# Unread matmuls at four waits of TensorE in a transformer layer with attention and LoRA experts on eight cores

## The chip, the cores and the metric

One Trainium2 chip, all 8 of its cores, in two dies of four. Time is device time in microseconds of the slowest core for one execution.

## What is computed

The input `x` is 4 x 1024 x 1024 in float32. Six modulation vectors per batch come from `silu(c) @ wmod`. The reference, cut to what matters:

```python
h = layernorm(x) * (1 + ca) + sa
q, k, v = heads(h @ Wq.T), heads(h @ Wk.T), heads(h @ Wv.T)      # 16 heads of 64
ctx = softmax(causal(q @ k.T) / 8) @ v
x = x + ga * (ctx @ Wo.T + bo)                                   # |ga| at least 0.25
h = layernorm(x) * (1 + cb) + sb
gates = softmax(top2(h @ gate_w.T + gate_b))                     # 8 experts
base = h @ W.T + b
x = x + gb * (base + sum(gates * (h @ lora_A.T) @ lora_B.T))     # LoRA experts of rank 16
```

## The kernel before

Two cores share a batch; each owns four of its eight row tiles of 128 (tiles alternate). Every large product is made of three single-pass float32r products of a high and a low part (hi x hi, hi x lo, lo x hi).

**Phase 1** (`attention_phase`) goes over eight pairs of heads. For each pair n there are 11 slots j. TensorE does in slot j, in this order: scores of unit j (`scores`, a unit is one head and one own row tile; units 0 to 7), transposes of the probabilities of unit j - 2 (`transposes`), in even slots from 4 on the product with V of a group of two units (`context`), and a share of the next pair's projections (`project`). In the last pair, n = 7, there is no next pair, and pieces of the output projection fill in by `OUT_PLAN`, from slot 5 on; they accumulate in `psX` (which phase 1 calls `psZ`), the first half of `psA` and the first half of `psB`. VectorE takes the row maximum (L842), divides by the row sum (L852, `Pb`), makes the low parts (L860) and sums the modulation weights (L903, `mod_acc`, from `late_w` loaded by SP's queue). ScalarE exponentiates (L691), makes high parts (L703) and copies `Wo_hi` (L825). GpSimd makes `Wo_lo` (L453). The engines run in written order and meet through semaphores; TensorE waits in `transposes(n, u)` for `norm_done` of unit u. The phase ends with a block end at which all engines wait for each other.

**Phase 2** (`feed_forward_phase`). TensorE does: the second half of the output projection of tile 1 (L1172, 24 matmuls), `gate_rows(0)` (L1185: four passes of a float32 product with ones, which spread `ga` over the partitions, from the diagonals that VectorE made at L1369 out of `g_abs`), the projection of tile 2 (48 matmuls), `gate_rows(1)`, then the projection of tile 3 with the transposes of tile 0's second norm between its matmuls, and `feed_forward(0)` to `feed_forward(3)`. Two waits in `output_projection(t)` for t of 2 and 3 matter: the low part of the context, and `po_free`, which `projection_bias` (L1382, `ob`) raises. `projection_bias(1)` waits for `o_done` of 2, that is for the projection of tile 2, because `ob` lies over the `c_hi` that this projection reads. VectorE's order is: `c_lo`, gate columns (L1360 to L1364), diagonals, a `Ww_lo` part, `projection_bias(0)`, the second diagonals, `gated_projection(0)` (L1392, L1395, L1398; it waits for `ga`), the statistics of the norm (L165 to L182), `normalize(0)`, a `Ww_lo` part, `residual(1)`. ScalarE's order: four `Ww_hi` (L1317), `gate_copy(0)` (L1285), four `Ww_hi`, `LB_hi`, `gate_copy(1)`. GpSimd follows with five of the eight `Ww_lo` (L1104) and `LB_lo` (L1155). `psH`, a whole bank, is first written by the transposes of the norm.

`warm_up` at the kernel's start issues eight matmuls whose result nobody reads; it is there before and after.

Of the kernel before, what the change touches and what calls it, by code (L numbers as in the profile page):

```python
# [25 lines left out]
P = 128  # L26
CORES = 8
B, S, E = 4, 1024, 1024
# [5 lines left out]
PAIRS = H // 2  # L34
NE, R = 8, 16
NAG = NE * R + NE
HALF = 512
# [13 lines left out]
UNITS = 2 * OWN  # L51
# [20 lines left out]
QUNIT, V0 = 0, 3  # L72
# [29 lines left out]
EARLY_RING = 8  # L102
NORM_ACT = 2
WARM_UP = 8
OWN_HALF, OTHER_HALF = range(2)


# [17 lines left out]
def parts_of(n, slot):  # L125

    if n == PAIRS - 2 and slot == SLOTS - 1:
        return [(n + 1, V0, 0, ZMM)]
    if n in (0, PAIRS - 1) and slot < 3:

        first = FIRST_V if n else ZMM
        return [(n, V0 + 1, 0, first)] if slot == 0 else [(n, V0 + 1, first, ZMM)] if slot == 1 and n else []
    return [(planned(n, unit), unit, sum(counts[:slot - first]), sum(counts[:slot - first + 1]))
            for unit, (first, counts) in PLAN.items()
            if 0 <= slot - first < len(counts) and planned(n, unit) is not None]
# [15 lines left out]
def zs_count(pair, unit):  # L151

    return pair * ZUNITS + unit + 1 - QK


def val(n, per, count):

    return n * per + count
# [26 lines left out]
def attention_phase(nc, x, c, wearly, wlate, wqkv, wo, w, lb, other_limit, mod_cols, identf, ones, ctxT, Wo, wo_at, ahead,  # L185
# [5 lines left out]
    with ExitStack() as ctx:  # L191
# [3 lines left out]
        def sem(name):  # L195
            return ctx.enter_context(nc.semaphore(name))
# [4 lines left out]
        Wo_hi, Wo_lo, Wo_in = Wo  # L201
# [13 lines left out]
        Qs, Qx, Ks = [], [], []  # L215
# [37 lines left out]
        def psum(name, shape):  # L253
            return ctx.enter_context(nc.psum_tensor(name, shape, F32))

        psA, psB, psX = banks
        psS = [psA, psB]
        psT = [psum("psT0", [P, HALF]), psum("psT1", [P, HALF])]
        psPV, psZ = psum("psPV", [P, HALF]), psX
# [20 lines left out]
        z_done, zs_done, qkhi_done, qklo_done, qx_done = (  # L280
            sem("z_done"), sem("zs_done"), sem("qkhi_done"), sem("qklo_done"), sem("qx_done"))
        vt_done, vhi_done, vlo_done = sem("vt_done"), sem("vhi_done"), sem("vlo_done")
        scores_done, max_done, exp_done, norm_done, rinv_done = (
            sem("scores_done"), sem("max_done"), sem("exp_done"), sem("norm_done"), sem("rinv_done"))
# [173 lines left out]
        def _(pe):  # L458
# [67 lines left out]
            def project(pair, unit, lo, hi):  # L526
                if lo == 0:
                    if pair:

                        pe.wait_ge(zs_done, zs_count(pair, unit - 1))  # L530
                    else:

                        pe.wait_ge(lnaff_done, len(FIRST_STEPS))
                    pe.wait_ge(w_ready, val(pair, 3, UNIT_OF[unit][0] + 1))
                for i in range(lo, hi):
                    weight, moving = projection_operands(unit, i // 3, i % 3)
                    out = psZ[:, :] if pair else first_bank[unit]
                    last = pe.matmul(out, weight, moving, start=i == 0, stop=i == ZMM - 1)  # L538
                if hi == ZMM:
                    last.then_inc(z_done, 1)  # L540

            def v_transposes(pair, half):
                pe.wait_ge(zs_done, zs_count(pair, V0 + half))

                if pair:
                    pe.wait_ge(ctx_done, val(pair, GROUPS, 0))
                    if pair % STEPS_PER_VECTOR == 0:
                        pe.wait_ge(late_copied, pair // STEPS_PER_VECTOR)
                if val(pair, 2, half):
                    pe.wait_ge(vlo_done, val(pair, 2, half))  # L550
                for i in range(4):
                    last = pe.transpose(psPV[:, i * P:(i + 1) * P], Zs[:, i * P:(i + 1) * P], identf[:, :])
                last.then_inc(vt_done, 1)

            def early_columns(group):

                pe.wait_ge(early_sum, KT * (group + 1))
                if group:

                    pe.wait_ge(mod_ready, 2 * group)  # L560
                for i in range(2 * len(MOD_GROUPS[group])):
                    last = pe.matmul(psPV[:, i:i + 1], early_acc[group][:, i * P:(i + 1) * P], ones[:, 0:1], start=True,
                                     stop=True)
                last.then_inc(early_cols, 1)
# [34 lines left out]
            def warm_up(count):  # L599

                for _ in range(count):
                    pe.matmul(psS[0][:, 0:HALF], W[0][:, 0, 0, :], W[0][:, 0, 0:HALF // P, :], start=True, stop=True)

            def late_columns(v):

                pe.wait_ge(late_acc, (v + 1) * KT)

                pe.wait_ge(ctx_done, val((v + 1) * STEPS_PER_VECTOR, GROUPS, 0 if v < len(LATE) - 1 else -1))
                for t in range(KT):
                    last = pe.matmul(psPV[:, t:t + 1], acc[:, t * P:(t + 1) * P], ones[:, 0:1], start=True, stop=True)  # L610
                last.then_inc(late_cols, 1)
# [26 lines left out]
            pe.wait_ge(w_ready, 1)  # L638
            warm_up(WARM_UP)
            early_columns(0)  # L640
# [8 lines left out]
            for n in range(PAIRS):  # L649
                for j in range(SLOTS):  # L650
                    parts = parts_of(n, j)
                    if j == 0:

                        pair, unit, lo, hi = parts[0]
                        covered = min(hi, LATER_COVER) if n else FIRST_COVER
                        project(pair, unit, lo, covered)
                        parts = [(pair, unit, covered, hi)] if covered < hi else []
                    if j < UNITS:
                        scores(n, j)
                    if j == 1:  # L660
                        v_transposes(n, 0)
                    if 2 <= j < UNITS + 2:
                        transposes(n, j - 2)
                    if j == 3:
                        v_transposes(n, 1)
                    if n == PAIRS - 1 and j == SLOTS - 2:
                        late_columns(len(LATE) - 1)
                    if j >= 4 and j % 2 == 0:
                        context(n, (j - 4) // 2)
                    if j == 0 and n and n % STEPS_PER_VECTOR == 0:  # L670
                        late_columns(n // STEPS_PER_VECTOR - 1)
                    for part in parts:
                        project(*part)
                    if n == PAIRS - 1:
                        for part in OUT_PLAN.get(j, ()):
                            output_projection(*part)
# [348 lines left out]
def feed_forward_phase(nc, x, mod_cols, identf, ones, ctxT, Wo, ahead, regions, banks, w, bo, bw, gate_b, out):  # L1025

    with ExitStack() as ctx:
# [6 lines left out]
        Wo_hi, Wo_lo, _ = Wo  # L1034
# [21 lines left out]
        def psum(name, shape):  # L1056
            return ctx.enter_context(nc.psum_tensor(name, shape, F32))
# [5 lines left out]
        psH = psum("psH", [P, 4, P])  # L1063

        def psO(t):

            if t == 0:
                return psX[:, :], psA[:, 0:HALF]
            return psF(t)[:, 0:HALF], psF(t)[:, HALF:E]
# [5 lines left out]
        c_his = [c_hi[:, 0], c_hi[:, 1], c_hi[:, 0], c_hi_third[:, :, :]]  # L1075
# [85 lines left out]
        def _(pe):  # L1161
            def output_projection(t, ks, halves=range(2)):
                if t >= 2 and 0 in ks:
                    pe.wait_ge(clo_done[t - 2], 1)

                    pe.wait_ge(po_free, t - 1)
                for k in ks:
                    hi = c_his[t][:, k, :]
                    operands = ((hi, Wo_hi), (hi, Wo_lo), (c_lo[:, t, k, :], Wo_hi))
                    for product, (tokens, weight) in enumerate(operands):  # L1170
                        for half in halves:
                            last = pe.matmul(psO(t)[half], tokens, weight[:, k, half * HALF:(half + 1) * HALF],  # L1172
                                             start=k == 0 and product == 0, stop=k == KT - 1 and product == 2)
                if KT - 1 in ks:
                    last.then_inc(o_done, 1)

            def gate_rows(i):

                pe.wait_ge(diag_done, (i + 1) * KT)
                if i:  # L1180

                    pe.wait_ge(ga_ready, 2)
                diag = (xn2, gb)[i]
                for half in range(2):
                    pe.matmul(psG[half][:, :], ones[:, :], diag[:, half * HALF:(half + 1) * HALF], start=True, stop=True  # L1185
                              ).then_inc(grow_done, 1)
# [72 lines left out]
            def output_projection_and_transposes(t):  # L1259
# [4 lines left out]
                norm_transposes(0, 1)  # L1264
                output_projection(t, range(4, KT))

            output_projection(1, range(KT), (1,))
            gate_rows(0)
            output_projection(2, range(KT))
            gate_rows(1)  # L1270
            output_projection_and_transposes(3)
# [373 lines left out]
```

## Time and profile before

| | |
|---|---|
| median of 3 runs | 586.41 us (585.32 to 586.83) |
| the profiled execution | 585.67 us |
| its span, on the slowest core (core 6) | 583.9 us; cores 574.3 to 583.9 |
| TensorE busy | 511.5 us (88%) |
| VectorE busy | 410.8 us (70%) |
| ScalarE busy | 245.9 us (42%) |
| GpSimd busy | 164.0 us (28%) |
| mean granted TensorE clock of the cores | 0.965 to 0.978 |

Times in the rows are us from the start of the span; a duration of one instruction may stand in ns. PE is TensorE, PEld its weight load, DVE is VectorE, ACT is ScalarE, POOL is GpSimd, SP the engine whose queue issues the DMAs. PEclk is the granted clock of TensorE as a share of 2.4 GHz. In brackets behind a row of a timeline stands how long the engine had been idle and which instruction ended that. Matmuls overlap in the records: a matmul's end is modelled, and the step between starts is what one costs in a stream.

### The profile page before, as it was taken

Reading aid. Unit: us, or ns where it says so; the run is one execution under the profiler, and the core shown is the slowest. Engines: PE = TensorE matmul, PEld = TensorE weight load, DVE = VectorE, ACT = ScalarE, POOL = GpSimd, SP = SyncE. Lnnn points to the kernel's source line nnn. Section 1 sums busy time; section 2 is a strip of 40 time slices with the busy share of each in tenths; the row PEclk is TensorE's granted clock in tenths of the full one; section 3 lists DMA queues with packets and bytes.
Section 4 is the critical chain, followed back from the end, with each engine's and each line's share of the span. In section 5 each row is a group of like instructions: output and inputs, shape, how many; then the busy total and the mean of one; then the engine's idle time right before and its main releaser. Section 6 shows DMA issues by size and latency. Waiting matters only on the chain. (4 is left out here: it accounts for less than half of the span.)

```text
span 583.9 us, 7414 instructions; the slowest of 8 cores (574.3 to 583.9 us)
## 1 busy us (share of the span) xinstructions
PE 511.5 (88%) x2712; PEld 425.2 (73%) x2712; DVE 410.8 (70%) x722; ACT 245.9 (42%) x474; POOL 164.0 (28%) x88
## 2 busy tenths in 40 slices
PE   0178986999999999999999999999967959699995
PEld 0166765887888887788787888888756847499995
DVE  4889648667865876875776776585397179878854
ACT  1327654444453553553364444445294144122220
POOL 1014672222221402502222222200059155100220
PEclk9999998999999999999999999999978988799998
DMA  7994044321422242142241231212098070110001
GB/s 210 339 345 150 1 116 172 86 84 48 118 99 73 73 144 74 73 145 74 73 140 41 90 110 54 72 38 72 8 326 296 1 221 14 37 36 2 37 36 73
DMA packets 16292, 61.34 MB, mean 105 GB/s; under 512 B 2304, under 2 KB 2688, under 8 KB 15232
## 3 DMA queue, kind: packets, MB, share of 16 engines
q1 hardware_dynamic: 16256, 60.87, 31.8%
q8 instruction: 22, 0.36, 0.3%
q14 instruction: 14, 0.11, 0.1%
HBM read 54.57 MB, written 2.10 MB: 97 GB/s over the span
## 5 line engine op out<-in xcount | busy, mean ns | idle before, releaser
L538 PE MATMUL psX<-hT_hi,W_hi 128*128 128x512 f32 x280 | 114.7, 409 | 0.7 <-ACT Zs L726 0.7
L538 PE MATMUL psX<-hT_hi,W_lo 128*128 128x512 f32 x280 | 110.2, 394 | 0.0
L538 PE MATMUL psX<-hT_lo,W_hi 128*128 128x512 f32 x280 | 110.2, 393 | 0.0
L433 POOL TENSOR_TENSOR W_hi<-W_in,ones 128x1024 fp32r<-128x1024 f32 x21 | 39.8, 1896 | 212.4 <-PE psX L538 207.1
L703 ACT ACTIVATE PT_hi<-psT 128x512 fp32r<-128x512 f32 (+1 forms) x96 | 47.1, 526 | 62.8 <-PE psT L503 62.3
L503 PE MATMUL psT<-identf,Pb 128*128 128x128 f32 x320 | 50.9, 287 | 14.7 <-DVE Pb L852 11.4
L860 DVE TENSOR_TENSOR PT_lo<-psT,PT_hi 128x512 fp32r<-128x512 f32 (+1 forms) x96 | 54.2, 591 | 10.9 <-ACT PT_hi L703 10.9
L538 PEld LDWEIGHTS psX<-hT_hi,W_lo 128*128 128x128 f32 x280 | 52.8, 188 | 11.2
L538 PEld LDWEIGHTS psX<-hT_hi,W_hi 128*128 128x128 f32 x280 | 53.1, 190 | 9.8 <-ACT Zs L726 1.1
L538 PEld LDWEIGHTS psX<-hT_lo,W_hi 128*128 128x128 f32 x280 | 53.1, 190 | 8.9
L842 DVE TENSOR_REDUCE negmax<-psB 128x1 f32<-128x512 f32 (+1 forms) x32 | 30.5, 954 | 36.9 <-PE psB L488 36.9
L503 PEld LDWEIGHTS psT<-identf,Pb 128*128 128x128 f32 x320 | 37.0, 146 | 25.2 <-DVE Pb L852 17.8
L852 DVE TENSOR_SCALAR Pb<-Pb,rinv 128x256 f32<-128x256 f32 (+1 forms) x64 | 53.0, 829 | 0.3
L438 POOL TENSOR_TENSOR W_lo<-W_in,W_hi 128x1024 fp32r<-128x1024 f32 x21 | 50.7, 2416 | 1.6
L522 PE MATMUL psPV<-PT_hi,Vs 128*128 128x256 f32 x192 | 48.8, 290 | 2.6 <-DVE Vs L887 2.5
L726 ACT ACTIVATE Zs<-psX 128x512 f32<-128x512 f32 x35 | 20.9, 598 | 63.9 <-PE psX L538 63.9
L523 PE MATMUL psPV<-PT_lo,Vs 128*128 128x256 f32 x192 | 46.5, 288 | 0.0
L522 PEld LDWEIGHTS psPV<-PT_hi,Vs 128*128 128x128 f32 x192 | 38.1, 198 | 5.5 <-issue 3.9
L903 DVE SCALAR_TENSOR_TENSOR mod_acc<-late_w,c_silu,mod_acc 128x1024 f32<-128x1024 f32 x28 | 39.8, 1423 | 2.4 <-DMA late_w<-in_wlate 2.3
L691 ACT ACTIVATE Pb<-psA,negmax 128x256 f32<-128x256 f32 (+1 forms) x32 | 22.1, 690 | 42.3 <-DVE negmax L842 42.3
L842 DVE TENSOR_REDUCE negmax<-psA 128x1 f32<-128x256 f32 (+1 forms) x32 | 21.7, 679 | 23.8 <-PE psA L488 23.8
L523 PEld LDWEIGHTS psPV<-PT_lo,Vs 128*128 128x128 f32 x192 | 38.3, 200 | 0.0
(262 smaller groups left out, 1049.3 us busy)
## 6 DMA issues: line engine op xcount, KB each, us to landing
late_w<-in_wlate SPq DMA_DIRECT2D x32, 512.0 KB, 5.1
W_in<-in_wqkv SPq DMA_DIRECT2D x23, 512.0 KB, 6.0
early_w<-in_wearly SPq DMA_DIRECT2D x16, 512.0 KB, 19.6
Ww_in<-in_w SPq DMA_DIRECT2D x4, 1160.0 KB, 16.5
xn<-in_x SPq DMA_DIRECT2D x8, 512.0 KB, 14.3
Qx<-Qs SPq DMA_DIRECT2D x16, 256.0 KB, 3.5
Wo_in<-in_wo SPq DMA_DIRECT2D x4, 1024.0 KB, 11.4
xt<-in_x SPq DMA_DIRECT2D x4, 512.0 KB, 10.4
```

What stands on the lines that cost most here:

```text
L433: pool.tensor_tensor(out=W[0][:, part, :, :], in0=W_in[:, n % 2, :, :], in1=ones[:, 0:1].rearrange("p (a b) -> p a b", a=1).broadcast_to([ ...
L438: pool.tensor_tensor(out=W[1][:, part, :, :], in0=W_in[:, n % 2, :, :], in1=W[0][:, part, :, :].bitcast(F32), op=ALU.subtract).then_inc(w_ ...
L503: last = pe.transpose(psT[i % 2][:, t * P:(t + 1) * P], Pb[:, u % 2, (k0 + t) * P:(k0 + t + 1) * P], identf[:, :])
L522: pe.matmul(psPV[:, q], v, hi[:, k, q], start=k == 0, stop=False)
L523: last = pe.matmul(psPV[:, q], v, lo[:, k, q], start=False, stop=k == tiles - 1)
L538: last = pe.matmul(out, weight, moving, start=i == 0, stop=i == ZMM - 1)
L691: act.activation(Pb[:, u % 2, 0:width], psS[u % 2][:, 0:width], ACT.Exp, bias=negmax[:, u:u + 1], accum_out=rowsum[:, u:u + 1]).then_inc(e ...
L703: act.activation(hi[:, k0:k0 + nk, q:q + P], psT[i % 2][:, 0:nk * P].rearrange("p (k q) -> p k q", q=P), ACT.Copy).then_inc(pthi_done, 1)
L842: dve.tensor_reduce(negmax[:, u:u + 1], psS[u % 2][:, 0:key_tiles(u) * P], AX.X, ALU.max, negate=True).then_inc(max_done, 1)
L852: dve.tensor_scalar(Pb[:, u % 2, 0:width], Pb[:, u % 2, 0:width], rinv[:, u:u + 1], None, ALU.mult).then_inc(norm_done, 1)
L860: dve.tensor_tensor(lo[:, k0:k0 + nk, q:q + P], psT[i % 2][:, 0:nk * P].rearrange("p (k q) -> p k q", q=P), hi[:, k0:k0 + nk, q:q + P].bit ...
L903: ins = dve.scalar_tensor_tensor(out=acc[:, :], in0=late_w[:, i % 2, :], scalar=c_silu[:, k:k + 1], in1=acc[:, :], op0=ALU.mult, op1=ALU.add)
```

## The change

Two new helpers, both called `keep_warm`, issue matmuls whose result is never read. In phase 1, pair 7, 10 of them stand in slot 4 between the scores of unit 4 and the transposes of unit 2, into `psZ` (behind a wait for the copy of the last V projection out of it), and 14 in slot 8 ahead of the transposes of unit 6, into the second half of `psA` (behind a wait for the exponential of unit 6). Their operands are `Qs[1]` and `Ks[1]`, 128x128 and 128x512. In phase 2, 24 stand ahead of `gate_rows(0)` and 20 between it and the projection of tile 2, both into `psH`, from `c_his[1]` and `Wo_hi`.

```diff
+KEEP_WARM = {4: 10, 8: 14}
+KEEP_WARM_GATES, KEEP_WARM_PROJECTION = 24, 20
...
+            def keep_warm(slot, count):
+
+                if slot < UNITS:
+                    pe.wait_ge(zs_done, zs_count(PAIRS - 1, V0 + 1))
+                    out = psZ[:, :]
+                else:
+                    pe.wait_ge(exp_done, val(PAIRS - 1, UNITS, UNITS - 1))
+                    out = psS[0][:, HALF:S]
+                for _ in range(count):
+                    pe.matmul(out, Qs[1][:, 0, 0:P], Ks[1][:, 0, 0:HALF], start=True, stop=True)
+
...
                     if j == 1:
                         v_transposes(n, 0)
+                    if n == PAIRS - 1 and j in KEEP_WARM:
+                        keep_warm(j, KEEP_WARM[j])
                     if 2 <= j < UNITS + 2:
                         transposes(n, j - 2)
...
+            def keep_warm(count):
+
+                for _ in range(count):
+                    pe.matmul(psH.rearrange("p a b -> p (a b)"), c_his[1][:, 0, :], Wo_hi[:, 0, 0:HALF], start=True,
+                              stop=True)
+
             output_projection(1, range(KT), (1,))
+            keep_warm(KEEP_WARM_GATES)
             gate_rows(0)
+            keep_warm(KEEP_WARM_PROJECTION)
             output_projection(2, range(KT))
             gate_rows(1)
             output_projection_and_transposes(3)
```

## Rows read from the trace of the kernel before

**Rows 1.** The view of all cores: span and mean granted TensorE clock.
```profile
core 2: 574.3 us, clock 0.975
core 4: 582.6 us, clock 0.970
core 6: 583.9 us, clock 0.974
```

**Rows 2.** Timeline of TensorE, core 6, pair 7: start, us, engine, line, operation.
```profile
428.08 1.54 PE L503 MATMUL psT<-identf,Pb 128*128 128x128 f32 x6 [2.58 <-DVE Pb L852]
...
437.55 0.41 PE L503 MATMUL psT<-identf,Pb 128*128 128x128 f32 x2 [1.63 <-DVE PT_lo L860]
...
443.14 0.40 PE L631 MATMUL psX<-Wo_hi,c_lo 128*128 128x512 f32 x1
447.68 1.54 PE L503 MATMUL psT<-identf,Pb 128*128 128x128 f32 x6 [4.14 <-DVE Pb L852]
```

**Rows 3.** Stretches, core 6: length, busy by engine (PE first), PEclk, DMA share, GB/s.
```profile
340.00:400.00 60.00, 59.41 (x335) 49.05 (x334) 41.97 (x69) 28.90 (x60) 11.21 (x6) 1.00 0.26 79
...
427.00:428.00 1.00, 0.00 (x0) 0.00 (x0) 1.00 (x2) 1.00 (x3) 0.61 (x1) 0.50 0.81 164
```

**Rows 4.** Timeline of TensorE, core 2: transposes of unit 6, first matmul of phase 2.
```profile
440.90 1.04 PE L503 MATMUL psT<-identf,Pb 128*128 128x128 f32 x6 [1.85 <-DVE Pb L852]
...
461.40 0.47 PE L1172 MATMUL psB<-Wo_hi,c_hi 128*128 128x512 f32 x1 [0.30 <-PEq L191]
```

**Rows 5.** Timeline of TensorE, core 4: pair 7, and the last projection.
```profile
437.23 0.41 PE L503 MATMUL psT<-identf,Pb 128*128 128x128 f32 x2 [2.20 <-DVE PT_lo L860]
...
502.88 1.19 PE L1172 MATMUL psB<-Wo_hi,c_hi_third 128*128 128x512 f32 x2 [4.83 <-DVE ob L1382]
```

**Rows 6.** Timeline of TensorE, core 6, phase 2 up to the last projection.
```profile
469.52 0.47 PE L1172 MATMUL psB<-Wo_hi,c_hi 128*128 128x512 f32 x1 [0.30 <-PEq L191]
...
470.06 0.39 PE L1172 MATMUL psB<-Wo_hi,c_lo 128*128 128x512 f32 x1
...
474.83 0.39 PE L1172 MATMUL psB<-Wo_hi,c_lo 128*128 128x512 f32 x1
481.29 3.78 PE L1185 MATMUL psG<-xn,ones 128*128 128x512 f32 x4 [6.07 <-DVE xn L1369]
...
495.83 1.88 PE L1185 MATMUL psG<-gb,ones 128*128 128x512 f32 x4
502.95 1.19 PE L1172 MATMUL psB<-Wo_hi,c_hi_third 128*128 128x512 f32 x2 [5.24 <-DVE ob L1382]
...
508.21 0.91 PE L1194 MATMUL psH<-identf,xn 128*128 128x128 f32 x4
```

**Rows 7.** Timeline of VectorE, core 6, pair 7: the last sum of modulation weights.
```profile
441.94 3.07 DVE L903 SCALAR_TENSOR_TENSOR mod_acc<-late_w,c_silu,mod_acc 128x1024 f32<-128x1024 f32 x1 [2.28 <-DMA late_w<-in_wlate]
```

**Rows 8.** Timeline of VectorE, core 6, from the gated projection to `ob`.
```profile
485.74 1.23 DVE L1392 TENSOR_TENSOR ob_first<-ob_first,ga 128x1024 f32<-128x1024 f32 x1 [0.26 <-ACT ga L1285]
487.00 1.23 DVE L1395 TENSOR_TENSOR xt<-xt,ob_first 128x1024 f32<-128x1024 f32 x1
...
490.92 2.54 DVE L168 TENSOR_TENSOR dm<-dm 128x4 f32<-128x4 f32 x1
...
496.95 1.44 DVE L178 SCALAR_TENSOR_TENSOR rtmp<-rstd,hvar 128x1 f32<-128x1 f32 x1
...
501.53 1.28 DVE L1382 TENSOR_TENSOR ob<-psB,bo_b 128x512 f32<-128x512 f32 x2
```

**Rows 9.** Timeline of ScalarE, core 6: second `ga` copy and what follows.
```profile
485.11 0.60 ACT L1285 ACTIVATE ga<-psG 128x512 f32<-128x512 f32 x1 [1.11 <-PE psG L1185]
485.60 4.35 ACT L1317 ACTIVATE Ww_hi<-Ww_in 128x1160 fp32r<-128x1160 f32 x4
```

**Rows 10.** Timeline of GpSimd, core 6: one `Wo_lo`, and the first `Ww_lo` behind `ga`.
```profile
443.89 3.32 POOL L453 TENSOR_TENSOR Wo_lo<-Wo_in,Wo_hi 128x1024 fp32r<-128x1024 f32 x1
...
487.90 2.88 POOL L1104 TENSOR_TENSOR Ww_lo<-Ww_in,Ww_hi 128x1160 fp32r<-128x1160 f32 x1 [8.61 <-ACT Ww_hi L1317]
```

## What the change was predicted to do

> **What bounds the kernel now.** I read the spans of the cores first. They run from 574.3 to 583.9 us, and core 6 sets the time [rows 1]. Then I read TensorE's timeline for every idle stretch from the last pair on. On core 6 there are six: 0.90, 2.58, 1.63 and 4.14 us inside pair 7, then 6.07 ahead of the gate rows and 5.24 ahead of the last projection [rows 2, 6]. Up to there TensorE is dense: between 340 and 400 us it is busy 59.41 of 60 us at a granted clock of 1.00, and all eight cores show 59.2 to 59.4 at 1.00 [rows 3].
>
> The reader is to see two things. First, the waits are ended by VectorE: its normalised probabilities, its gate diagonals, its `ob`. Second, after four of the waits (2.58, 4.14, 6.07, 5.24) the granted clock stands at 0.50, which is 1.2 instead of 2.4 GHz; ahead of 428.08 it does so already [rows 3], and the work behind them runs at half speed. All eight cores show 0.50 behind the 2.58, the 6.07 and the 5.24, and seven of eight behind the wait ahead of the last-but-one transposes. The change fills those four waits, so two questions matter: where TensorE's half speed is on the path to the end, and what an earlier TensorE sets off.
>
> **Place 1, slot 4 of pair 7, 10 matmuls.** A 128x512 matmul of this kind goes out every 0.227 us at full clock: 21 steps from 470.06 to 474.83 [rows 6]. Ten are 2.3 us in a wait of 2.58 [rows 2]: they fit. `psZ` has long been copied, so the added wait is met. Full speed from 428.08 makes the work behind it some 2.5 us quicker, but nothing takes that up. The next transposes start at 437.55, 9.47 after 428.08 [rows 2]. On core 4, where the clock came back sooner, they wait 2.20 instead of 1.63 and start at 437.23, 9.46 after its own 427.77 [rows 5]. Then VectorE waits 2.28 us for the DMA of `late_w` and runs L903 for 3.07 us [rows 7]. The transposes of slot 8 follow at 447.68, 10.13 after 437.55 on core 6 and 10.12 on core 4, though core 4 ran at half clock in between. I cost place 1 at 0. It also leaves a wait of 2.2 us at 435 us on every core. On the three cores that have that wait now (4, 5, 7) the clock fell behind it. On the five where it is 1.5 to 1.9 us it didn't.
>
> **Place 2, slot 8, 14 matmuls.** They start where TensorE's work ends, 443.14 plus a step, some 443.4 [rows 2]. They take 14 x 0.227 = 3.2 us, to 446.6, and 1.1 us of idle is left before 447.68. `exp_done` of unit 6 came at 439.9, so the wait costs nothing. Behind 447.68 TensorE has no idle until the end of the block, and every engine waits for it there. From these transposes to the next block takes 469.52 - 447.68 = 21.84 us on core 6 [rows 2, 6]. On core 2, the one core at full clock there, it takes 461.40 - 440.90 = 20.50 [rows 4]. The other cores have 21.8 to 23.2. Gain on core 6: 1.3 us, straight on the path. Should the clock fall in the 2.2 us wait of place 1, the 14 start up to 1.2 us later and give back up to 0.4.
>
> **Place 3, ahead of the gate rows, 24 matmuls.** They take 5.45 us in a wait of 6.07 [rows 6] and write `psH`, which nobody uses yet. They fit with 0.6 us to spare. The wait's end, 481.29, hangs on VectorE alone: it lies 11.77 after the block's start on core 6, and 11.75 to 11.78 on all eight. The gate rows take 3.78 us at half and 1.88 at full clock [rows 6]. What takes up those 1.9 us? VectorE waits for `ga` only 0.26 us [rows 8]; it is busy up to 485.48 with other work. So the gain is 0.26 there and no more. ScalarE though goes on behind its second `ga` copy at once: its four `Ww_hi` copies start at 485.60 [rows 9] and would start at 483.7. GpSimd starts its `Ww_lo` two copies later, at 487.90 [rows 10], and would start near 486.0.
>
> That is a collision. GpSimd's operations and VectorE's SBUF-to-SBUF ones exclude each other here. L168, on 128x4 elements, takes 2.54 us, and L178, on 128x1, takes 1.44, each up to the end of a GpSimd operation [rows 8]. L903 takes 3.07 us [rows 7], and the GpSimd operation beginning during it takes 3.32 [rows 10]. Today L1395 starts at 487.00 [rows 8], ahead of GpSimd's first, and slips through in 1.23 us. With GpSimd starting at 486.0, inside L1392 (485.5 to 486.7), L1395 is shut out until GpSimd's first ends at 489.25, and ends at 490.35 instead of 488.23. Now the rest in turn, with 2.5 us for a GpSimd operation behind its wait, as in L1104's first: 488.23, where L1395 ends, to 490.74 (487.90 + 2.84, the next one's start). GpSimd's second ends at 492.85, its third at 495.5, `LB_lo` at 497.85. L166, L168 and L169 get one gap each, at 492.9, 495.6 and 497.9, and L178 finds GpSimd done. The chain then reaches its first L182 at 499.0, against 498.4 now. Place 3 therefore costs 0.6 us at `ob`. If L1395 isn't shut out, L169 takes the gap at 496.5 and the chain is 0.9 us earlier. I take +0.6, the value L903's row supports, and keep -0.9 as the other end.
>
> The Trainium skill (page "SBUF — State Buffer", section "SBUF: two separate sides") says the pair of ports that VectorE and GpSimd share is an exclusive lock held for a whole instruction, and counts VectorE operations with two SBUF inputs among those that take it. L1395 has two. By that rule place 3 works against the change, as my sum has it; were only the small operations shut out, it would be the -0.9.
>
> **Place 4, between gate rows and the projection of tile 2, 20 matmuls.** They take 4.5 us ahead of real work that needs no wait. With G the start of the gate rows, they end at G + 1.9 + 4.5 = 6.4, the 48 matmuls of tile 2 take 10.9 to G + 17.3, and gate rows 1 take 1.9 to G + 19.2. What hides this is VectorE: `projection_bias(1)`, which needs that projection, starts at 501.53 = G + 20.2 [rows 8]. The cover is 2.7 us; without it every one of the 4.5 us would count. The last projection starts at 502.95 = G + 21.66 (21.67 to 21.71 on the others) [rows 6], with +0.6 at G + 22.3. So its wait shrinks from 5.2 to 3.1 us. Does the clock hold over 3.1? In the rows it held over 1.5 to 1.9 us and fell behind 2.20 and 2.58, so it more likely falls. It falls later, however. Core 4's came just ahead of its start and the half clock was over sooner: from the last projection to the end it took 582.6 - 502.88 = 79.7, core 6 583.9 - 502.95 = 80.95 [rows 1, 5, 6]. Cores 5 and 7 have 79.6 and 79.7, cores 1 and 2 80.0 and 79.5, cores 0 and 3 81.3 and 81.0. A full clock throughout would give 12 matmuls in 2.7 instead of 5.26 us [rows 6] and 0.3 on the transposes, so 2.8 in all, and the ScalarE and VectorE chain behind (transposes, `h2n`, `h_lo`) moves with it. For my case I take 0.7, halfway between core 6's own (0) and core 4's (1.3).
>
> **The sum.** On core 6: place 1 nothing, place 2 -1.3, place 3 +0.6, places 3 and 4 for the last projection -0.7. That is -1.4: a span of 582.5, and with 1.8 us around it (585.67 - 583.9) an execution of 584.3. The median of the runs, 586.41, is 0.74 above the profiled one. I predict 586.41 - 1.4 = **585.0 us**.
>
> **The rivals.**
> *B, the clock holds to the end of the projections.* L1395 is not shut out, the last projection starts 0.9 earlier, its wait is 1.6 us (G + 19.2 to G + 20.8), and the 2.8 come whole: -1.3 - 0.9 - 2.8 = -5.0, less 0.4 from place 2: 581.8. For it: TensorE's waits of 1.6 kept the clock. Against it: L903's row.
> *C, `ob` comes when it does today,* the two effects of place 3 cancelling: the wait is 2.5 us and the clock falls on some cores. -1.3 and -0.9: 584.2.
> *D, the unread matmuls don't hold the clock.* Then they fill idle time only. Place 4 still hides under its 2.7 us, and the time stays 586.4. Against it: the same form of matmul at L1172 brought the clock back from 0.50.
> *E, slower: more TensorE work lowers the granted clock of the dense stretches.* Place: everything from the last projection to the end, about 72 us of TensorE. Price: a clock of 0.90 there makes it 72 x 0.1 / 0.9 = 8.0 us longer, so 593.0. It decides from a loss of 3.2 us, that is a clock of 0.96. Against it: 1.00 on eight cores in 60 dense us [rows 3]. The Trainium skill (page "TensorE: Matmul & The Clock Gate", section "Seeing it yourself") warns of 13/16 of the clock once three cores of a die run dense matmuls; these rows disagree.
>
> **How the numbers follow.** My case 0.50, B 0.15, C 0.17, D 0.08, E 0.04, other losses (an overrun at place 2 or 3 while the clock is low) 0.06. A measurement of this kernel tells 0.3%, 1.76 us, from no change: 584.65 and 588.17 are the bounds. My case by itself spans 584.0 to 586.2, by where the clock falls on the core that ends last, and a quarter of it lies below 584.65. With B whole and 0.7 of C that makes faster 0.40, slower 0.08 (E and most of the rest), same 0.52. The range goes from 581.6, just under B's 581.8, to 587.0, D's 586.4 and the spread of the runs above it; outside stay E, the losses and the faster third of B, some 0.17.
>
> **What would show it.** Granted clock 1.00 behind 428, 447.7 and 481.3; block end to transposes 20.5 to 21.3 us; gate rows 1.9 us. L1395 near 3.6 us long and `ob` near G + 22.2 would prove the collision; L1395 at 1.23 us and `ob` at G + 20.8 would prove B. The last wait of TensorE, 3.1 or 1.6 us, and the clock behind it, decide the rest. I am wrong if `ob` moves otherwise, or if the clock holds over 3 us.

## The result, and the profile after

The changed kernel takes 583.92 us, the median of 11 runs, against 585.94 for the kernel before, also of 11. The ratio is 0.9965 with a 95% interval of 0.9954 to 0.9977. That is 2.05 us, with 1.3 to 2.7 as the ends. In two runs of the changed kernel (600.83 and 611.82 us) the cores of a die ran at a lower granted clock throughout, as runs of the kernel before do elsewhere too; the ratio leaves them out.

The profiled execution took 583.92 us. Its spans, from the view of all cores:

```profile
core 0: 581.2 us, clock 0.990
core 1: 582.1 us, clock 0.993
core 2: 580.4 us, clock 0.978
core 3: 578.7 us, clock 0.985
```

TensorE's timeline of core 0 around the four places (lines have moved: the transposes of pair 7 are now L505, the output projection L1187, the gate rows L1200, `ob` L1405):

```profile
436.65 0.42 PE L505 MATMUL psT<-identf,Pb 128*128 128x128 f32 x2 [2.21 <-DVE PT_lo L875]
...
443.90 3.35 PE L615 MATMUL psA<-Ks,Qs 128*128 128x512 f32 x14
447.09 0.82 PE L505 MATMUL psT<-identf,Pb 128*128 128x128 f32 x6
...
467.38 0.47 PE L1187 MATMUL psB<-Wo_hi,c_hi 128*128 128x512 f32 x1 [0.30 <-PEq L193]
479.24 1.98 PE L1200 MATMUL psG<-xn,ones 128*128 128x512 f32 x4 [0.73 <-DVE xn L1392]
501.42 0.89 PE L1187 MATMUL psB<-Wo_hi,c_hi_third 128*128 128x512 f32 x2 [3.04 <-DVE ob L1405]
```

Against [rows 2, 6] the reader is to see four things. The wait ahead of the last-but-one transposes is gone (4.15 on this core before; cores 1 and 7 keep 1.0). The one ahead of the gate rows is 0.73 instead of 6.07, and they take 1.98 us instead of 3.78. The one ahead of the last projection is 3.04 instead of 5.24. And the 2.21 at 436.65 is a wait that only three cores had before. Stretches of core 0: length, busy time of PE, PEld, DVE, ACT and POOL, PEclk, DMA:

```profile
438.24:439.24 1.00, 1.00 (x6) 1.00 (x6) 1.00 (x3) 1.00 (x3) 1.00 (x1) 0.50 0.88 258
450.00:470.00 20.00, 19.70 (x107) 16.66 (x107) 3.67 (x7) 4.41 (x7) 5.25 (x4) 1.00 0.08 19
480.00:497.00 17.00, 17.00 (x73) 13.41 (x72) 16.59 (x27) 6.39 (x7) 11.71 (x4) 1.00 0.00 2
502.42:503.42 1.00, 1.00 (x4) 0.72 (x4) 0.97 (x2) 0.00 (x0) 0.00 (x0) 0.50 0.00 0
506.00:576.00 70.00, 69.00 (x396) 66.20 (x394) 50.62 (x143) 17.64 (x44) 7.15 (x3) 1.00 0.08 31
```

The clock is at 1.00 from place 2 to the last projection. It is at 0.50 behind the 2.2 us wait (on six cores of eight) and behind the 3.0 us wait (on seven). VectorE and GpSimd of core 0, in the stretch where a collision was forecast:

```profile
483.35 1.22 DVE L1415 TENSOR_TENSOR ob_first<-ob_first,ga 128x1024 f32<-128x1024 f32 x1
484.60 3.61 DVE L1418 TENSOR_TENSOR xt<-xt,ob_first 128x1024 f32<-128x1024 f32 x1
...
490.89 2.54 DVE L170 TENSOR_TENSOR dm<-dm 128x4 f32<-128x4 f32 x1
493.47 2.32 DVE L171 SCALAR_TENSOR_TENSOR dm<-dm,st 128x4 f32<-128x4 f32 x1
...
496.64 0.22 DVE L180 SCALAR_TENSOR_TENSOR rtmp<-rstd,hvar 128x1 f32<-128x1 f32 x1
```
```profile
484.06 3.07 POOL L1119 TENSOR_TENSOR Ww_lo<-Ww_in,Ww_hi 128x1160 fp32r<-128x1160 f32 x1 [6.81 <-ACT Ww_hi L1340]
```

The addition of `x`, L1395 of before at 1.23 us [rows 8], takes 3.61. GpSimd began 0.54 us ahead of it, inside L1415, where in [rows 10] it began 0.90 behind it. L170 and L171 (L168 and L169 of before) end 14.2 and 16.6 us behind the start of the gate rows, and L180 finds GpSimd done, at 0.22 us.

The path, cut at five instructions that each core has (us, lowest to highest of the cores, from TensorE's timelines of the two profiled executions):

| stretch | before | after |
|---|---|---|
| transposes of unit 2 to those of unit 6 | 19.57 to 19.64 (core 2: 17.31) | 19.58 to 19.97 |
| those to the next block | 21.81 to 23.17 (core 2: 20.50) | 20.29 to 20.50 |
| block to gate rows | 11.75 to 11.78 | 11.85 to 11.88 |
| gate rows to last projection | 21.66 to 21.71 | 22.16 to 22.20 |
| last projection to the end | 79.45 to 81.32, mean 80.22 | 79.75 to 79.91 (core 1: 78.24), mean 79.62 |

By the means (before without core 2 in the first two rows) that is +0.17 - 1.81 + 0.10 + 0.49 - 0.60 = -1.65 us. These are two single executions; the 2.05 us is from all runs.

### The profile page after: what moved, and what is told of

Its sections match the earlier page's. It is cut to its first block and busy times, and to the rows that moved or that the text cites. A ratio compares the mean times of both kernels' runs of the same rounds, so it can differ in the third digit from the quotient of the medians.

```text
span 582.1 us, 7550 instructions; the slowest of 8 cores (578.7 to 582.1 us)
## 1 busy us (share of the span) xinstructions
PE 519.2 (89%) x2780; PEld 432.1 (74%) x2780; DVE 411.2 (71%) x722; ACT 245.5 (42%) x474; POOL 167.0 (29%) x88
## 5 line engine op out<-in xcount | busy, mean ns | idle before, releaser
L505 PE MATMUL psT<-identf,Pb 128*128 128x128 f32 x320 | 49.5, 281 | 13.3 <-DVE Pb L867 8.0
L867 DVE TENSOR_SCALAR Pb<-Pb,rinv 128x256 f32<-128x256 f32 (+1 forms) x64 | 54.3, 848 | 0.3
L505 PEld LDWEIGHTS psT<-identf,Pb 128*128 128x128 f32 x320 | 35.7, 142 | 23.8 <-DVE Pb L867 15.0
L524 PE MATMUL psPV<-PT_hi,Vs 128*128 128x256 f32 x192 | 46.8, 281 | 2.0 <-DVE Vs L902 1.8
L741 ACT ACTIVATE Zs<-psX 128x512 f32<-128x512 f32 x35 | 20.9, 598 | 62.2 <-PE psX L540 62.2
L525 PE MATMUL psPV<-PT_lo,Vs 128*128 128x256 f32 x192 | 44.6, 280 | 0.0
L524 PEld LDWEIGHTS psPV<-PT_hi,Vs 128*128 128x128 f32 x192 | 36.4, 190 | 5.0 <-issue 3.5
L706 ACT ACTIVATE Pb<-psB,negmax 128x512 f32<-128x512 f32 (+1 forms) x32 | 28.9, 904 | 19.8 <-DVE negmax L857 19.8
## 6 DMA issues: line engine op xcount, KB each, us to landing
early_w<-in_wearly SPq DMA_DIRECT2D x16, 512.0 KB, 16.6
Ww_in<-in_w SPq DMA_DIRECT2D x4, 1160.0 KB, 16.6
```

The costliest lines, as they stand in the source:

```text
L505: last = pe.transpose(psT[i % 2][:, t * P:(t + 1) * P], Pb[:, u % 2, (k0 + t) * P:(k0 + t + 1) * P], identf[:, :])
L524: pe.matmul(psPV[:, q], v, hi[:, k, q], start=k == 0, stop=False)
L525: last = pe.matmul(psPV[:, q], v, lo[:, k, q], start=False, stop=k == tiles - 1)
L706: act.activation(Pb[:, u % 2, 0:width], psS[u % 2][:, 0:width], ACT.Exp, bias=negmax[:, u:u + 1], accum_out=rowsum[:, u:u + 1]).then_inc(e ...
L867: dve.tensor_scalar(Pb[:, u % 2, 0:width], Pb[:, u % 2, 0:width], rinv[:, u:u + 1], None, ALU.mult).then_inc(norm_done, 1)
```

## The experiments

Each was timed in five rounds against the kernel before. My theory, M: place 2 brings the gain, place 1 nothing, place 3 loses by the collision of GpSimd with VectorE, place 4 is free because VectorE is late. Its rivals: half clock costs time wherever it stands, or places 3 and 4 bring it.

**e1, place 1 alone.**
```diff
-KEEP_WARM = {4: 10, 8: 14}
-KEEP_WARM_GATES, KEEP_WARM_PROJECTION = 24, 20
+KEEP_WARM = {4: 10}
+KEEP_WARM_GATES, KEEP_WARM_PROJECTION = 0, 0
```


> Only place 1 (10 unread matmuls in slot 4 of pair 7). Theory M (what TensorE gains at place 1 is taken up by waits on VectorE): time unchanged, within 0.3 us of the kernel before; the transposes of slot 4 start about 0.04 us later against the ones of slot 3, the wait ahead of unit 4's transposes becomes 2.2 us on all cores, the transposes of unit 6 start 19.6 us after those of unit 2 as before. Rival R (half speed costs time wherever it stands): about 2.5 us less work at half clock, so 1 to 2.5 us faster.

Measured: 1.0001 (0.9988 to 1.0013). Core 4, TensorE:

```profile
427.29 1.04 PE L505 MATMUL psT<-identf,Pb 128*128 128x128 f32 x6 [0.33 <-DVE Pb L867]
431.68 1.07 PE L505 MATMUL psT<-identf,Pb 128*128 128x128 f32 x8 [1.35 <-DVE PT_lo L875]
...
436.69 0.41 PE L505 MATMUL psT<-identf,Pb 128*128 128x128 f32 x2 [2.20 <-DVE PT_lo L875]
...
446.82 1.54 PE L505 MATMUL psT<-identf,Pb 128*128 128x128 f32 x6 [4.13 <-DVE Pb L867]
```

The transposes of unit 2 run at full clock (1.04 us instead of 1.54), and what they gain reappears as waits of 1.35 and 2.20 us. The transposes of unit 6 come 19.5 us after those of unit 2, on seven cores of eight (19.6 before). Place 1 is worth nothing, as M has it.

**e2, place 2 alone** (`KEEP_WARM = {8: 14}`, nothing in phase 2).

> Only place 2 (14 unread matmuls in slot 8 of pair 7). Theory M: transposes of unit 6 to the next block take 20.5 us instead of 21.8 to 23.2, the rest as before: 1.3 us faster, ratio 0.9978. Rival R2 (the waits of the block end move with other engines, not TensorE): unchanged.

Measured: 0.9974 (0.9959 to 0.9988), 1.5 us. Core 1:

```profile
441.57 3.36 PE L615 MATMUL psA<-Ks,Qs 128*128 128x512 f32 x14
...
445.92 1.04 PE L505 MATMUL psT<-identf,Pb 128*128 128x128 f32 x6 [0.99 <-DVE Pb L867]
...
466.39 0.47 PE L1187 MATMUL psB<-Wo_hi,c_hi 128*128 128x512 f32 x1 [0.30 <-PEq L193]
```

From 445.92 to 466.39 it is 20.47 us, and 20.29 to 20.51 on all cores. One place of the four gives most of what the change gives.

It is not free on every core. Core 2:

```profile
426.16 1.54 PE L505 MATMUL psT<-identf,Pb 128*128 128x128 f32 x6 [2.58 <-DVE Pb L867]
...
444.67 0.82 PE L505 MATMUL psT<-identf,Pb 128*128 128x128 f32 x6
```

On this core and on core 4 these transposes come 18.5 us behind those of unit 2. In all runs without place 2 the cores that are early there, as core 2 of the kernel before, have 17.3 to 17.5. There the wait is shorter (1.85 us [rows 4]), the clock held over it, and the 14 matmuls delay the transposes by some 1.2 us. These two cores end at 579.2 and 578.8 us, the last one at 583.1, so the time of the slowest core doesn't show it.

**e3, place 3 alone** (`KEEP_WARM = {}`, 24 and 0).

> Only place 3 (24 unread matmuls ahead of the gate rows, none behind them). Theory M (collision): gate rows 1.9 us instead of 3.8, VectorE's addition of x takes 3.6 us instead of 1.2 because GpSimd gets there first, the last projection starts 22.2 us after the gate rows instead of 21.7, its wait grows to about 7.5 us and the clock falls behind it: 0.5 us slower than before, ratio 1.001. Rival R (the gate rows are on the path): 1.9 us faster, ratio 0.997.

Measured: 1.0000 (0.9990 to 1.0010). Core 6, TensorE and VectorE:

```profile
481.31 1.98 PE L1200 MATMUL psG<-xn,ones 128*128 128x512 f32 x4 [0.75 <-DVE xn L1392]
484.08 0.70 PE L1187 MATMUL psA<-Wo_hi,c_hi 128*128 128x512 f32 x2 [0.79 <-DVE ob_first L1405]
...
503.43 1.19 PE L1187 MATMUL psB<-Wo_hi,c_hi_third 128*128 128x512 f32 x2 [6.46 <-DVE ob L1405]
```
```profile
486.67 3.61 DVE L1418 TENSOR_TENSOR xt<-xt,ob_first 128x1024 f32<-128x1024 f32 x1
```

For comparison the first matmuls of tile 2's projection in the kernel before, core 6:

```profile
484.08 1.46 PE L1172 MATMUL psA<-Wo_hi,c_hi 128*128 128x512 f32 x2
```

The gate rows at full speed bring no gain. The projection of tile 2 starts 2.77 us behind their start, and 2.79 in the kernel before: it writes `psA`, and has to wait until VectorE has read it into `ob_first`. Then 22.12 to 22.14 us to the last projection on all cores, and L1418 at 3.61, are the collision. The wait is 6.5 instead of the 7.5 that I expected, most of it because of these 0.79 us for `ob_first`. The 0.5 us loss itself is too small for this interval; the rows show it, the time doesn't.

**e4, places 3 and 4** (`KEEP_WARM = {}`).

> Places 3 and 4 (24 and 20), nothing in pair 7. Theory M: the last projection starts 22.2 us after the gate rows, its wait is 3.0 us, the clock falls on most cores but comes back after 3.5 us, so the stretch from there to the end is 79.8 us on nearly all cores instead of 79.5 to 81.3: with the 0.5 us lost before it, 0 to 0.8 us faster than before. Rival R3 (place 4 brings most of the gain of the whole change): 1.5 to 2 us faster.

Measured: 1.0000 (0.9983 to 1.0016). The wait is 3.03 to 3.06 us, as forecast. I had the clock fall on nearly all cores. It fell on four; on the others (1, 2, 5, 7) it held, and the last stretch is 78.05 to 78.29 us instead of 79.7 to 81.7. Core 3, which ends last in the profile, is one on which it fell, and no time is won. Places 3 and 4 together are worth nothing measurable.

**e5, 13 more unread matmuls in the wait that is left.**
```diff
+KEEP_WARM_LAST = 13
...
             gate_rows(1)
+            keep_warm(KEEP_WARM_LAST)
             output_projection_and_transposes(3)
```


> The change, and 13 more unread matmuls (3.0 us) in the wait that it leaves ahead of the last projection. Theory M: the clock stays at 1.00 there, the stretch from the last projection to the end is 78.2 us as on core 1 of the changed kernel instead of 79.8; start of that projection still 22.2 us after the gate rows, or up to 0.1 later. 1.6 us faster than the change, 3.6 us faster than before: ratio 0.994. Rival V (VectorE's chain behind the last projection is as late anyway): no faster than the change, ratio 0.9965.

Measured: a median of 582.79 us. The runs of the kernel before beside e5 to e8 scatter from 585.0 to 592.9 us, which makes these ratios wide: 0.9927 (0.9895 to 0.9959) here, 0.9918, 0.9901 and 0.9884 for e6, e7 and e8, each with some 0.004 either way. So e5 to e8 are read by their rows; their medians are set against the 583.92 us of the change, which come from other rounds and carry no interval. Core 7:

```profile
500.62 3.55 PE L1286 MATMUL psH<-Wo_hi,c_hi 128*128 128x512 f32 x13
504.24 0.70 PE L1188 MATMUL psB<-Wo_hi,c_hi_third 128*128 128x512 f32 x2
```

No core shows 0.50 behind it, and the last stretch is 77.99 to 78.35 us on all eight: the 1.6 us exist, and VectorE's chain follows. By medians 1.1 us of them arrive. That is an indication and no more.

**e6, GpSimd held back behind the addition of `x`.**
```diff
             for k in range(KT):
+                if k == 5:
+                    pool.wait_ge(x1_done, 1)
                 if k not in ON_DVE:
                     weight_lo(pool, k)
```


> The change, and GpSimd holds its third Ww_lo back until VectorE has issued and finished the addition of x (L1418 of the changed kernel). Theory M (collision): that addition is back at 1.23 us, GpSimd's operations end when they did before, the last projection starts 21.7 us after the gate rows instead of 22.2; its wait is 2.5 us; the clock falls on some cores. 0.5 us faster than the change, more on cores where the clock holds: ratio 0.995. Rival P (the 3.6 us are a memory effect of ScalarE or TensorE, not GpSimd's order): still 3.6 us and 22.2.

Measured: median 583.13 us. Core 7, VectorE:

```profile
484.85 1.23 DVE L1420 TENSOR_TENSOR xt<-xt,ob_first 128x1024 f32<-128x1024 f32 x1
...
487.62 1.25 DVE L168 SCALAR_TENSOR_TENSOR dm<-mean,st 128x4 f32<-128x4 f32 x1
...
488.97 2.54 DVE L170 TENSOR_TENSOR dm<-dm 128x4 f32<-128x4 f32 x1
...
495.00 1.50 DVE L180 SCALAR_TENSOR_TENSOR rtmp<-rstd,hvar 128x1 f32<-128x1 f32 x1
```
```profile
486.15 7.98 POOL L1119 TENSOR_TENSOR Ww_lo<-Ww_in,Ww_hi 128x1160 fp32r<-128x1160 f32 x3 [8.65 <-DVE xt L1420]
```

The addition is back at 1.23 us on all cores, GpSimd starts behind it, and the last projection 21.58 to 21.61 us behind the gate rows instead of 22.2. The order of GpSimd and VectorE was the cause, nothing else was changed. The wait is 2.42 to 2.47 us and the clock still falls behind it on seven cores (79.6 to 80.5 us for the last stretch; core 1 78.9).

**e7, GpSimd held back behind the norm of tile 0** (`xn_done` in place of `x1_done`).

> The change, and GpSimd holds its third Ww_lo back until VectorE has issued the normalised row of tile 0 (behind the statistics). Theory M: the statistics take 3 us instead of 8, VectorE reaches ob early and waits there for the projection of tile 2, which the 20 unread matmuls of place 4 delay to 17.4 us after the gate rows; the last projection starts 19.2 us after them, TensorE has no wait there and the clock holds. 3.0 + 1.6 us faster than the change if GpSimd, now ending 8 us later, still ends ahead of feed_forward(0): ratio 0.988. Rival L (GpSimd's later operations shut VectorE out behind ob instead): half of it is given back, ratio 0.992.

Measured: median 581.71 us. The last projection starts 18.9 us behind the gate rows on every core, without a wait, 3.3 us earlier than in the change. Half of that is given back, as rival L had it: the last stretch is 80.4 to 82.9 us. Core 4, VectorE:

```profile
498.08 3.17 DVE L1417 TENSOR_TENSOR ob<-ob,ga 128x1024 f32<-128x1024 f32 x1
501.28 3.30 DVE L1420 TENSOR_TENSOR xt<-xt,ob 128x1024 f32<-128x1024 f32 x1
```
```profile
491.14 9.02 POOL L1119 TENSOR_TENSOR Ww_lo<-Ww_in,Ww_hi 128x1160 fp32r<-128x1160 f32 x3 [13.84 <-DVE xn L1440]
```

Now GpSimd shuts out the same two operations of the next tile, and `feed_forward(0)` waits 1.95 us.

**e8, the same without place 4.**

> As the one before, without the 20 unread matmuls of place 4. Theory M: they are now on the path; the projection of tile 2 ends 12.9 us after the gate rows, the last projection starts 15 to 17 us after them (VectorE's Ww_lo part and GpSimd's operations decide), a wait under 2 us, the clock holds: 2 to 4.5 us faster than the kernel with place 4, ratio 0.981 to 0.985. Rival L: the chain behind is VectorE's and GpSimd's, and the time stays within 0.5 us of the kernel with place 4.

Measured: median 580.81 us. The last projection starts 15.37 to 15.41 us behind the gate rows on every core. So the 20 unread matmuls, free in the change, cost 3.5 us of the start as soon as VectorE isn't late. They take 4.5 us by themselves; without them the projection of tile 2 waits 0.79 us for `ob_first`, as in e3, and starts 2.77 us behind the start of the gate rows instead of 6.38. The last stretch grows to 81.7 to 84.7 us, with a wait of 3.45 us ahead of `feed_forward(0)` on core 1, half clock behind it, and L1420 again at 3.59. So much of it is given back: from the gate rows to the end it is 98.5 us in the mean and 100.3 in e7, and by medians e8 is 0.9 us ahead, where M had 2 to 4.5. My expectation missed here, and the time lies nearer to rival L.

**e9, and VectorE's order turned.**
```diff
             residual(1)
-            statistics(1)
-            normalize(1)
             for k in ON_DVE[2:]:
                 weight_lo(dve, k)
             norm_lo(0)
+            statistics(1)
+            normalize(1)
             residual(2)
```


> As e8 (GpSimd behind the norm of tile 0, no place 4), and VectorE makes its last two Ww_lo parts and the low part of tile 0's hidden rows ahead of the statistics of tile 1. Theory M (what e8 gave back was VectorE shut out behind ob, by which feed_forward(0) waited 3.5 us): that wait is 0 to 0.5 us, the clock holds throughout, last projection to end 79 us instead of 81.7 to 84.7: 2.5 to 4 us faster than e8. Rival W: the same time is lost one stage later (xa of tile 0 comes late): within 1 us of e8.

Measured, on a second chip, four runs: 577.29 us, ratio 0.9865 (0.9845 to 0.9884). Core 0:

```profile
503.06 0.62 PE L1189 MATMUL psB<-Wo_hi,c_lo 128*128 128x512 f32 x2
503.52 0.34 PE L1228 MATMUL psG<-Ww_hi,h_hi 128*128 128x384 f32 x1
```

`feed_forward(0)` (L1228) follows the projection without a gap. This is the fastest version, 6.2 us ahead of the change on the same chip. As e8 ran on the first chip, the two are compared by rows: from the gate rows to the end the cores take 96.1 us in the mean, and 98.5 in e8.

**e10, e9 without place 3; e11, e9 without any unread matmul.**

> As e9 without the 24 unread matmuls ahead of the gate rows. Theory M: with the collision gone, the projection of tile 2 is on the path to ob, and with it the gate rows at half clock: last projection 17.2 us after the gate rows instead of 15.4, 1.8 us slower than e9. Rival G (the gate rows are hidden in any order): same as e9.

> As e9 without any unread matmul. Theory M: 1.8 us (place 3) and 1.4 us (place 2) slower than e9, place 1 nothing: 3.2 us. Rival G: 1.4 us slower.

Measured: 579.22 us, 0.9885 (0.9868 to 0.9902), and 580.52 us, 0.9913 (0.9898 to 0.9928). The medians agree with M: 1.9 and 3.2 us above e9. The rows confirm only part, so this agreement is partly luck. From the gate rows to the end e9 has 95.4 to 96.8 us (mean 96.1), e10 96.1 to 98.2 (96.9), e11 96.2 to 97.2 (96.6), the change on this chip 100.3 to 101.4. Place 3 is thus worth 0.5 to 0.8 us here and not 1.8, and the intervals of e9 and e10 overlap. The last projection starts 14.8 to 16.7 us behind the gate rows in e9 (mean 16.0) and 15.9 to 17.8 in e10 (16.6), where I had 15.4 and 17.2. Two things make the difference small. Tile 2's projection starts 2.79 us behind the start of the gate rows in e10 and 2.2 to 2.8 in e9, where `ob_first` holds it for 0.3 to 0.4 us: the speed of the gate rows is hidden in this order as well, as rival G had it, and only what follows at half clock counts. And on die 0 e9 runs most of that projection at a granted clock of 0.81, of which the next run shows more.

**e12, the change itself on the second chip.**

> The changed kernel itself, on the same chip as e9 to e11, to compare with. Last projection 22.2 us after the gate rows, clock falls behind the 3.0 us wait on most cores; 2 us faster than before (0.9965), 5 to 7 us slower than e9 if theory M of e9 holds.

Measured: 583.50 us, 0.9959 (0.9946 to 0.9973). Stretches of core 0:

```profile
460.00:472.00 12.00, 11.70 (x60) 9.71 (x59) 4.23 (x5) 5.32 (x6) 2.98 (x3) 1.00 0.33 54
474.00:486.00 12.00, 12.00 (x42) 8.80 (x42) 11.83 (x25) 5.23 (x6) 4.79 (x3) 0.81 0.57 190
...
502.00:570.00 68.00, 67.80 (x387) 64.90 (x386) 51.57 (x146) 17.52 (x44) 7.17 (x3) 1.00 0.09 32
```
A stretch of core 5:
```profile
447.00:454.00 7.00, 7.00 (x39) 6.18 (x37) 2.42 (x6) 1.43 (x3) 4.40 (x2) 0.81 0.01 2
```
The last projection of core 0 and what stands ahead of it:
```profile
472.62 6.34 PE L1285 MATMUL psH<-Wo_hi,c_hi 128*128 128x512 f32 x24
478.94 2.39 PE L1200 MATMUL psG<-xn,ones 128*128 128x512 f32 x4
...
501.13 0.70 PE L1187 MATMUL psB<-Wo_hi,c_hi_third 128*128 128x512 f32 x2 [1.61 <-DVE ob L1405]
```

The granted clock is 0.81 here, neither 1.00 nor 0.50. The 24 unread matmuls take 6.34 us instead of 5.60 and the gate rows 2.39 instead of 1.98. The start 22.0 to 22.2 us behind the gate rows is as expected. The wait is not: it is 0.9 to 1.7 us, as TensorE was slower ahead of it, and the clock held behind it on all eight cores. That part of the expectation fell. On die 1 the 0.81 also stands between the transposes of unit 6 and the next block, where TensorE is on the path: this stretch takes 20.9 to 23.3 us there, and 20.3 to 20.5 on die 0.

## Why the prediction came out as it did

Forecast: 585.0 from a median of 586.41, 1.4 us less. Measured: 2.05 less, with the ends at 1.3 and 2.7. The median of 583.92 lies 1.1 us below the forecast, and 0.5 of that is the kernel before, which over 11 runs has 585.94 and not 586.41. I had given 0.52 to a time that can't be told from no change; the measured gain is clear of zero. The mechanism came as written at the places where a run tests it, with the exceptions below.

- **Place 1, nothing.** Shown by e1: 1.0001, the gain turned into waits of 1.35 and 2.20 us. The 2.2 us wait on every core came as written; the clock fell behind it on six of eight. One premise was too wide, that half clock in between changes nothing. In the kernel before, VectorE of core 7 ran L903 without a wait for its DMA and then waited for the scores of a TensorE at half clock:

```profile
438.55 1.23 DVE L842 TENSOR_REDUCE negmax<-psB 128x1 f32<-128x1024 f32 x1 [1.03 <-PE psB L488]
```

Its transposes of unit 6 came 19.57 us behind those of unit 2, those of core 2, at full clock there, 17.31. So where `late_w` is early, the 2.2 us wait that place 1 leaves can cost time. What it costs by itself no run shows.
- **Place 2, -1.3.** The mechanism is shown by e2. The size was too small: I read 21.84 on core 6, but the seven cores without core 2 had 22.16 in the mean, and the after has 20.35. That is 1.8, less the 0.17 that the 14 matmuls overrun by where they start late (0.4 was my bound). Net 1.6. That the 14 matmuls cost some 1.2 us on cores that are early (e2), I hadn't.
- **Place 3, +0.6.** Shown: 3.61 us for the addition (forecast 3.6), the two operations behind it ending 14.2 and 16.6 us behind the gate rows (14.3 and 16.6), start 22.2 behind them (22.3), undone by e6 with one wait. The cost is 0.5, and 0.1 more between block and gate rows, which I hadn't and for which no cause is shown. The Trainium skill (page "SBUF — State Buffer", section "SBUF: two separate sides") calls the pair of ports of VectorE and GpSimd a lock held for a whole instruction; the 3.61 agree, and so do the 3.17 and 3.30 of e7.
- **Place 4, free.** Shown in two ways: e4 has no time to its name either way, and e8, in which VectorE isn't late, starts the last projection 3.5 us sooner without the 20. One step of its working failed: I wrote that the work behind needs no wait and that all 4.5 us would count without cover. It waits for `ob_first` until 2.77 us behind the start of the gate rows (e3, e8), so the 20 move it by 3.6.
- **The last wait, 3.1 us, and a clock that falls.** Measured 3.00 to 3.05, and it fell on seven cores. I took 0.7 us for the last stretch. The mean moved by 0.6, but cores 0, 3 and 6, which had 81 us, moved by 1.1 to 1.5, to the 79.8 that core 4 had before; my halfway value was for them too careful. In e4 the clock held behind the same wait on four of eight, so how it falls on a core is not settled by the wait's length alone. My sign of being wrong, a clock that holds over 3 us, thus came true on core 1 of the change.
- **Rival E, a lower clock.** Here a reading did not carry over to the second chip. I put the rival at 0.04 and wrote that the rows, 1.00 on eight cores in 60 dense us, disagree with the Trainium skill (page "TensorE: Matmul & The Clock Gate", section "Seeing it yourself"), which warns of 13/16 of the clock once three cores of a die are dense. On the first chip they did. On the second the same kernel ran at 0.81, the level of that warning, from 474 to 488 us on die 0, and in four stretches of 4 to 10 us on die 1. The price was not that of the rival, though. Of the 72 us that the rival meant it took some 7 us, on die 1 alone, and on die 0 it lay where TensorE had room. On die 1 it made the stretch to the block end 1.2 us longer in the mean than on die 0, which is on the path. The ratio there is 0.9959 all the same.

So the terms of the sum that were mis-sized are place 2 (1.6 instead of 1.3) and the last stretch of the late cores (1.1 and more instead of 0.7). Less the 0.6 lost at place 3 and just ahead of it (0.5 and 0.1) they give 2.1 us.

## What to carry to other kernels

An idle engine whose clock falls costs only what the work behind it has no other wait to absorb: cut the path at instructions that every core has, compare the stretches, and fill only the wait whose slow work nobody covers. Before speeding an engine up, ask which other engine it releases and into whose operations that one will run; here holding GpSimd back by one wait and turning VectorE's order was worth 5 us without any unread matmul (e11), more than twice the change. Unread work that is free behind a late engine is on the path once that engine is early, and on a core whose wait is shorter than the work (e2, core 2).

## What the runs showed of the hardware that I had not expected

The granted clock has a level of 0.81 in the profiles of the second chip and in none of the others. Counted in 1 us slices from 420 us on, over all cores, it stands for 177 us in the change (e12), 152 in e9, 102 in e10 and 58 in e11, which has no unread matmul, in stretches of up to 14 us. In the kernel before, the first profile of the change and e1 to e8 no core shows it for 2 us in a row. More unread work goes with more of it here. That it is caused by it is not shown, since each kernel has one profile. Matmuls of 128x512 go out every 0.26 us in it (24 in 6.34 us) instead of 0.23.

Full clock held behind idle stretches of 3.0 us on one core of eight in the change and on four of eight in e4, and behind 4.5 us of idle the first matmuls of core 1 of the kernel before still ran at full clock (0.69 us for two, where a core at half clock needs 1.19), and it fell within 1 us of them. Behind 2.2 us it fell on six of eight in the change and in e1, and on five in e5, e6 and e12.
